# A two-layer attention kernel: opening stage, scores 16 steps ahead, and row maxima moved by SyncE

**Trace summary.** The page is one execution under the profiler, slowest core; times in us unless marked ns, Lnnn a source line. Parts: engine busy times, 40 slices in busy tenths (PEclk is TensorE's granted clock), DMA queues, the critical chain, the costliest instruction groups (busy, mean ns, idle before and its releaser), DMA issues.

```text
span 1564.5 us, 22690 instructions
## 1 busy us (share of the span) xinstructions
PE 1397.0 (89%) x7872; PEld 609.8 (39%) x7872; DVE 1137.0 (73%) x1265; ACT 956.5 (61%) x1089; POOL 751.5 (48%) x524
## 2 busy tenths in 40 slices
PE   3799999999999999989989989988999899899874
PEld 2454444444444445433333333333333333333321
DVE  5687767777777777768777777767887777777781
ACT  2265556555555554546667667666776667677664
POOL 7555555555666564524344434534443543445212
PEclk9999999999999999989999999999999999999898
DMA  6334445555554544343443344344334433433402
GB/s 188 126 115 147 148 148 159 156 156 161 163 151 150 148 147 122 114 131 94 130 118 108 115 132 129 96 125 132 109 116 145 130 103 123 127 96 101 138 25 70
DMA packets 157298, 199.03 MB, mean 127 GB/s; under 512 B 62496, under 2 KB 63904, under 8 KB 157120
## 3 DMA queue, kind: packets, MB, share of 16 engines
q1 hardware_dynamic: 130752, 194.43, 40.6%
q10 hardware_dynamic: 26432, 3.15, 1.4%
HBM read 76.42 MB, written 19.66 MB: 61 GB/s over the span
## 4 chain that ended last, share of the span: by engine, by line
PE 56%; DMA 15%; DVE 9%; ACT 7%; issue 5%; SPq 4%; POOL 1%; ACTq 0%; POOLq 0%; DVEq 0%
PE ctx_bank L809 16%; PE pair L793 16%; PE misc L753 11%; PE pair L776 10%; DMA q_tile<-max_rows 8%; ACT probs L554 6%; DVE row_max L639 4%; DMA resid<-in_x 4%; DVE acc_y L659 4%; SPq L256 2%; PE misc L820 1%; DMA inv_rows<-inv_flat 1%; PE misc L822 1%; ACT v L524 1%; DMA inv_sum<-inv_rows 1%
## 5 line engine op out<-in xcount | busy, mean ns | idle before, releaser
L639 DVE TENSOR_REDUCE row_max<-pair 128x2 f32<-128x1024 f32 x768 | 928.0, 1217 | 272.6 <-PE pair L776 269.1
L554 ACT ACTIVATE probs<-pair 128x1024 f32<-128x1024 f32 x768 | 783.2, 1026 | 540.2 <-PE pair L793 513.5
L793 PE MATMUL pair<-q_tile,k_tile 64*128 64x512 f32 (+1 forms) x1536 | 444.3, 480 | 53.1 <-DMA q_tile<-max_rows 34.8
L776 PE MATMUL pair<-k_tile,q_tile 64*128 64x512 f32 (+1 forms) x1536 | 380.5, 414 | 52.6 <-ACT probs L554 47.4
L809 PE MATMUL ctx_bank<-probs,v 128*32 128x512 f32 x3072 | 416.1, 614 | 4.9 <-ACT ctx_sb L563 3.1
L793 PEld LDWEIGHTS pair<-q_tile,k_tile 64*128 64x128 f32 (+1 forms) x1536 | 179.0, 188 | 492.3 <-issue 293.8
L442 POOL TENSOR_TENSOR ctx_sb<-ctx_sb,inv_sum 128x512 f32<-128x512 f32 x64 | 81.9, 1280 | 422.0 <-DMA inv_sum<-inv_rows 414.7
L776 PEld LDWEIGHTS pair<-k_tile,q_tile 64*128 64x128 f32 (+1 forms) x1536 | 195.4, 191 | 117.4 <-ACT probs L554 80.7
L431 POOL TENSOR_TENSOR acc_y<-probs 128x1024 f32<-128x1024 f32 x64 | 151.2, 2385 | 13.1 <-ACT probs L554 11.4
L440 POOL TENSOR_TENSOR context<-ctx_sb,inv_sum 128x512 f32<-128x512 f32 x32 | 41.1, 1285 | 215.8 <-issue 107.3
L809 PEld LDWEIGHTS ctx_bank<-probs,v 128*32 128x32 f32 x3072 | 61.4, 108 | 138.6 <-issue 131.9
(11 more groups left out here) (64 smaller groups left out, 1036.7 us busy)
## 6 DMA issues: line engine op xcount, KB each, us to landing
q_tile<-hi_q SPq DMA_DIRECT2D x96, 256.0 KB
k_tile<-hi_k SPq DMA_DIRECT2D x96, 256.0 KB
inv_sum<-inv_rows SPq DMA_DIRECT2D x96, 256.0 KB
q_tile<-lo_q SPq DMA_DIRECT2D x48, 256.0 KB
k_tile<-lo_k SPq DMA_DIRECT2D x48, 256.0 KB
x_tile<-in_x SPq DMA_DIRECT2D x16, 512.0 KB, 5.4
mask_b<-in_mask SPq DMA_DIRECT2D x32, 256.0 KB, 5.9
k_tile<-hi_q SPq DMA_DIRECT2D x32, 256.0 KB
```

Source lines behind the costliest of these rows:

```text
L554: act.activation(probs[:, t % RING], pair[t_tenancy(t) % 3][:, :], ACT.Exp, scale=SCALE[layer(m)]).then_inc(exp_done, 1)
L639: dve.tensor_reduce(dst, pair[s_tenancy(t) % 3][:, :], AX.X, ALU.max).then_inc(reduce_done, 1)
L776: done = pe.matmul(bank[:, j], q_tile[rows, par, slot, c * P:(c + 1) * P], k_tile[rows, par, slot], start=True, stop=True)
L793: done = pe.matmul(bank[:, j], k_tile[rows, par, slot, c * P:(c + 1) * P], q_tile[rows, par, slot], start=True, stop=True)
```

**Old kernel.**

| | us |
|---|---|
| median of 3 runs (1565.0 to 1573.5) | 1565.21 |
| profiled execution, its time | 1566.32 |
| span in its profile | 1564.5 |
| PE busy in the span | 1397.0 (89%) |
| DVE busy | 1137.0 (73%) |
| ACT busy | 956.5 (61%) |
| POOL busy | 751.5 (48%) |

**Computes.**

```python
# layer 0: mask is the input cond, one row of 512 for each batch
q = x.T @ Wq0.T                                # heads of 32
logits = (scale * q @ q.T * cmask + (1 - cmask) * NEG) * rmask
x = x + (softmax(logits) @ q @ Wo0.T).T
# layer 1
Q, K, V = Wq1 x, Wk1 x, Wv1 x                  # heads of 16
att = (Q @ K.T * 0.25 + b) * m + (1 - m) * NEG
x = x + softmax(att) @ V
```

**Patch.**

- The opening stage projects, splits and stacks batch 0 alone; the projections of batches 1 and 2 stand between the first scores. `memset`s are spread over DVE and ACT, the mask product of batch 0 is DVE's, and small loads move to ScalarE's queue.
- `scores` runs 16 steps ahead of `scores_t` (14 before). The last maxima of a group are therefore reduced at step 7 and not at step 1.
- The special rows stand at stride 16, 32 or 64 over the whole tile, so one transfer each fills them; half a stack takes 8 transfers in both layers, and the maxima take one transfer in layer 1 (two before).
- SyncE issues store and load of the maxima (ScalarE before). In a group it issues: store of the maxima, parts 0 and 1 of the half stack, spread of the sums, load of the maxima, parts 2 to 7.
- `total`, `read_sums` and `invert` stand one step later.

```diff
-AHEAD = 14
+AHEAD = 16
...
+    def stack_parts(m):
+        if m < B:
+            return (("q", "Q", 0, "hi"), ("q", "Q", 2, "hi"), ("k", "Q", 0, "hi"), ("k", "Q", 1, "hi"),
+                    ("q", "Q", 1, "lo"), ("k", "Q", 2, "lo"))
+        return (("q", "Q", 0, "hi"), ("q", "Q", 1, "lo"), ("q", "Q", 2, "hi"), ("k", "K", 0, "hi"),
+                ("k", "K", 1, "hi"), ("k", "K", 2, "lo"))
...
-            def stack_half(m, half):
+            def stack_part(m, half, i):
                 par = m % 2
-                loaded = stack_loaded[half, par]
                 hs = slice(4 * half, 4 * half + 4)
-                if m >= 2:
+                if i == 0 and m >= 2:
                     sp.wait_ge(t_full, step0(m - 2) + 4 * groups(m - 2) * (half + 1))
-                for tile, kind, order in ((q_tile, "Q", ("hi", "lo", "hi")), (k_tile, "Q" if m < B else "K", ("hi", "hi", "lo"))):
+                if i < 6:
+                    tile, kind, blk, part = stack_parts(m)[i]
                     n = m - B if kind == "K" else m
-                    sp.wait_ge(hi_done[kind], 2 * n + half + 1)
-                    sp.wait_ge(lo_done[kind], 2 * n + half + 1)
-                    buf = part_buffer(kind, m)
-                    for blk, part in enumerate(order):
-                        src = hi[buf] if part == "hi" else lo[buf]
-                        sp.dma_start(tile[blk:P:4, par, hs].rearrange("p s t -> p (s t)").bitcast(F32), src[:, half].bitcast(F32)).then_inc(loaded, 16)
+                    if part == "hi":
+                        sp.wait_ge(hi_done[kind], 2 * n + half + 1)
+                    else:
+                        sp.wait_ge(lo_done[kind], 2 * n + half + 1)
+                    src = (hi if part == "hi" else lo)[part_buffer(kind, m)]
+                    dst = (q_tile if tile == "q" else k_tile)[blk:P:4, par, hs].rearrange("p s t -> p (s t)")
+                    sp.dma_start(dst.bitcast(F32), src[:, half].bitcast(F32)).then_inc(stack_loaded[half, par], 16)
+                else:
+                    tile, edges = (q_tile, q_edges) if i == 6 else (k_tile, k_edges)
+                    if m < B:
+                        dst, src, rows = tile[31:P:32, par, hs], edges[0][m], 4
+                    else:
+                        dst, src, rows = tile[15:P:16, par, hs], edges[1][m - B], 8
+                    sp.dma_start(dst.bitcast(F32), src.unsqueeze(1).broadcast_to([rows, 4, T])).then_inc(stack_loaded[half, par], 16)
+
+            def stack_half(m, half, first=0, last=8):
+                for i in range(first, last):
+                    stack_part(m, half, i)
+
+            def store_max(gg):
+                sp.wait_ge(max_t_done, gg + 1)
+                sp.dma_start(max_rows[gg], max_t[:, :]).then_inc(max_stored, 16)
+
+            def load_max(gg):
+                m, g = batch_of(gg)
+                par = m % 2
+                sp.wait_ge(max_stored, 16 * (gg + 1))
+                if gg > 0:
+                    sp.wait_ge(t_full, 8 * gg - 7)
                 if m < B:
-                    sp.dma_start(q_tile[115:P:4, par, hs].bitcast(F32), q_edges[0, m].unsqueeze(1).broadcast_to([4, 4, T])).then_inc(loaded, 16)
-                    sp.dma_start(k_tile[115:P:4, par, hs].bitcast(F32), k_edges[0, m].unsqueeze(1).broadcast_to([4, 4, T])).then_inc(loaded, 16)
+                    dst = q_tile[63:P:64, par, 4 * g:4 * g + 4]
+                    src = max_rows[gg].rearrange("(b hl jq) c -> hl jq b c", b=4, hl=2)
                 else:
-                    for ab in range(2):
-                        at = slice(64 * ab + 51, 64 * ab + 64, 4)
-                        sp.dma_start(q_tile[at, par, hs].bitcast(F32), q_edges[1, m - B].unsqueeze(1).broadcast_to([4, 4, T])).then_inc(loaded, 16)
-                        sp.dma_start(k_tile[at, par, hs].bitcast(F32), k_edges[1, m - B].unsqueeze(1).broadcast_to([4, 4, T])).then_inc(loaded, 16)
+                    dst = q_tile[31:P:32, par, 2 * g:2 * g + 2]
+                    src = max_rows[gg].rearrange("(b ah pq) c -> ah pq b c", b=4, ah=4)
+                sp.dma_start(dst.bitcast(F32).rearrange("a s (q b c) -> a (s q) b c", b=4, c=32), src).then_inc(max_loaded, 16)
...
             load_mask(0)
-            sp.wait_ge(edges_set, 1)
-            for r in range(2):
-                sp.dma_start(q_edge_sb[0][:, r], mask).then_inc(keep_loaded, 16)
-            sp.dma_start(bias_col[:, 0:1], bias.unsqueeze(0).broadcast_to([B, 1])).then_inc(keep_loaded, 16)
             sp.dma_start(ident[:, :], ident_in).then_inc(ident_loaded, 16)
-            load_x(1)
             for k, w in (("q1", wq1_t), ("k1", wk1_t), ("v1", wv1_t)):
                 sp.dma_start(w_raw[k], w.rearrange("(c p) o -> p c o", p=P)).then_inc(w_loaded[k], 16)
-            sp.dma_start(w_o[:, :], wo0_t.rearrange("(c p) o -> p c o", p=P)).then_inc(wo_loaded, 16)
+            sp.wait_ge(edges_set, 2)
+            sp.wait_ge(keep_loaded, 48)
+            sp.wait_ge(mrow_step, 4)
+            sp.dma_start(q_edges[0], q_edge_sb[0]).then_inc(edges_stored, 16)
+            sp.dma_start(k_edges[0], k_edge_sb[0]).then_inc(edges_stored, 16)
+            load_x(1)
             sp.wait_ge(edges_set, 5)
-            sp.wait_ge(keep_loaded, 48)
-            for l in range(2):
-                sp.wait_ge(mrow_step, 4 + 4 * l)
-                sp.dma_start(q_edges[l], q_edge_sb[l]).then_inc(edges_stored, 16)
-                sp.dma_start(k_edges[l], k_edge_sb[l]).then_inc(edges_stored, 16)
-            sp.wait_ge(edges_stored, 64)
+            sp.wait_ge(mrow_step, 8)
+            for r in range(2):
+                sp.dma_start(q_edges[1][:, 4 * r:4 * r + 4], q_edge_sb[1]).then_inc(edges_stored, 16)
+                sp.dma_start(k_edges[1][:, 4 * r:4 * r + 4], k_edge_sb[1]).then_inc(edges_stored, 16)
             sp.wait_ge(tiles_set, 2)
-            stack_half(0, 0)
+            stack_half(0, 0, 0, 6)
+            sp.wait_ge(edges_stored, 96)
+            stack_half(0, 0, 6, 8)
             load_mask(1)
             stack_half(0, 1)
             load_x(2)
+            sp.dma_start(w_o[:, :], wo0_t.rearrange("(c p) o -> p c o", p=P)).then_inc(wo_loaded, 16)
+            load_mask(2)
+            sp.wait_ge(tiles_odd_set, 2)
             stack_half(1, 0)
-            load_mask(2)
+            store_max(0)
+            load_max(0)
             load_x(3)
...
+                    stack = None
                     if m < B:
                         if g == 0:
-                            stack_half(m + 1, 1)
+                            stack = (m + 1, 1)
+                        elif m < B - 1:
+                            stack = (m + 2, 0)
+                    elif g < 2 and m + 1 < M:
+                        stack = (m + 1, g)
+                    if gg + 1 < 6 * B:
+                        store_max(gg + 1)
+                    if stack:
+                        stack_half(*stack, 0, 2)
+                    if gg >= 1:
+                        spread_sums(gg - 1)
+                    if gg + 1 < 6 * B:
+                        load_max(gg + 1)
+                    if stack:
+                        stack_half(*stack, 2, 8)
+                    if m < B:
+                        if g == 0:
                             if m >= 2:
                                 store_x1(m - 2)
                             if m < B - 2:
                                 load_x(m + 4)
                             elif m == B - 1:
                                 load_x(B + 2)
-                        else:
-                            if m < B - 1:
-                                stack_half(m + 2, 0)
-                            if m >= 1:
-                                load_resid(m - 1)
-                    elif g < 2 and m + 1 < M:
-                        stack_half(m + 1, g)
+                        elif m >= 1:
+                            load_resid(m - 1)
                     if m == B and g == 0:
                         store_x1(B - 2)
                         load_resid(B - 1)
                     if gg >= 1:
-                        spread_sums(gg - 1)
...
-            pool.memset(q_edge_sb[0], 0.0).then_inc(edges_set, 1)
-            pool.memset(q_tile[:].bitcast(F32), 0.0).then_inc(tiles_set, 1)
+            pool.memset(zero[:, :], 0.0).then_inc(zero_set, 1)
+            pool.memset(q_edge_sb[0][:, 1:4:2], 0.0).then_inc(edges_set, 1)
+            pool.memset(k_edge_sb[0][:, 1:4:2], -1.0).then_inc(edges_set, 1)
             split_x(0)
-            pool.memset(q_edge_sb[1][:, 2:4], 0.0).then_inc(edges_set, 1)
-            pool.memset(q_edge_sb[1][:, 0:2], 1.0).then_inc(edges_set, 1)
-            for l in range(2):
-                pool.memset(k_edge_sb[l][:, 2:4], -1.0).then_inc(edges_set, 1)
+            pool.memset(q_edge_sb[1][:, 1:4:2], 0.0).then_inc(edges_set, 1)
+            pool.memset(q_edge_sb[1][:, 0:4:2], 1.0).then_inc(edges_set, 1)
+            pool.memset(k_edge_sb[1][:, 1:4:2], -1.0).then_inc(edges_set, 1)
```

(133 more changed lines are left out.)

**Effect.** Run time went up by 9.5%.

The kernel after takes 1717.46 us (median of 4 runs, 1712.4 to 1724.4), against 1569.34 us before: a ratio of 1.0947, 95% interval 1.0885 to 1.1008. It is slower by 148 us.

A forecast was written before the change was run, and what follows sets the result against it. The prediction took PE to bound the kernel in steady state. From 1565 us it took 45 us for waits and 15 us for the opening, and added 10 us for late stack parts: 1515 us, range 1480 to 1555.

The forecast's parts named there:

- Opening, 15 us saved: Before the first exponential: projecting batch 0 alone moves its start from 70.2 to near 54 us, saving 15 us.
- The wait for the maxima vanishes, 45 us saved: PE at a group's first transposed score: earlier store and load of the maxima end the wait, 45 us saved, mostly layer 1.
- Cost of the new order in layer 0, 10 us: Layer 0: six of eight half-stack parts issued behind the sums land late, about 0.3 us a group, 10 us over 31 groups.
- The way to the other side: Layer 0 stack parts land 3 to 4 us late per group, layer 1 idle only changes cause: about 1630 us; slower, chance 0.09.

**Why the prediction was wrong.**

The main cause of the loss of 148 us is that the new order of issues on SyncE brings the load of the residual in layer 0 too late: it stands behind the sums, the maxima and six parts of a half stack, lands 6.9 us after the projection to which DVE adds it (2.0 us before the change, medians of 15 batches), and PE waits behind DVE. With that load alone moved ahead of the sums, layer 0 fell from 725.9 to 644.4 us, and the ratio from 1.0947 to 1.0523. The rest came from two further late issues: the reciprocal of the sums one step later, and the maxima of layer 1 queued behind the output block (store of an output, load of the next y). With all of it mended, and `total` and the sums copy back too, the kernel took 1501.8 us, 0.9565 of the kernel before, with the new opening, 16 ahead, the stride and the maxima on SyncE in place. The losses were in the order of issues and steps.

- **Opening, 15 us saved: right.** The first exponential starts at 49.1 us in place of 68.1 us, 19 us saved (the prediction read 70.2 us as that start; it was the second).
- **The wait for the maxima vanishes, 45 us saved: the first step that failed.** The prediction looked at when the maxima exist, and took it that SyncE would issue them then. In the third group of a batch of layer 1 SyncE was itself waiting, 6.7 us in the case shown, for an output to land. PE's wait for the maxima stayed at 36.5 us (34.8 before), in fewer and longer waits, 33.4 us of it at the start of fourth groups. With the output block issued behind the maxima, and the residual and the reciprocal of layer 1 mended before, no matmul waited for the maxima again; layer 1 fell by a further 48 us to 831.4 us, 40 us less than before the change. The mechanism was sound, the issue time was not. How much of the 40 us comes from that wait is not separated. The prediction also called this wait the most frequent end of PE's idle time; in front of matmuls the wait for ACT's exponential was larger in the kernel before (total us, times, longest):

```profile
PE pair L776 <- ACT probs L554: 47.4, 76, 0.7
```

- **Cost of the new order in layer 0, 10 us: the step that decided the outcome.** It walked the new list only as far as the parts of the stacks, and found them about in time, as they were (one wait of 0.5 us for them between 150 and 630 us). It did not ask what stood after them. The transfer behind them, the residual, already had DVE waiting 38.2 us in 14 waits in the kernel before, so it had to be looked at. Its new place cost 81 us. The length of the delay decided it: with the residual of the old kernel moved behind the sums and nothing else, the time rose by 11 us only (one run).
- **The matmuls of the sums (`total`), the copy of the sums and their reciprocal one step later: not priced at all.** The reciprocal was worth 37 us in layer 1 and 55 us in layer 0, the latter after the other places were mended, and only together with 16 ahead: with 14 ahead and the reciprocal of layer 0 left late the kernel took 1510.7 us. POOL's wait for the inverse sums was the longest of any compute engine but ACT's in the kernel before, and the prediction does not mention it; POOL's next work (the scaled context, the split of x) was what PE needed. What the steps of `total` and of the sums copy cost by themselves stays open: with both put back layer 0 took 654.7 us, against 645.2 us without, on another chip.
- **The price of a stall** was left at its idle time. In the layer 0 group shown, PE's granted clock was 1.00 ahead of the stall and 0.73 in the 6.3 us behind it, and four matmuls took 3.67 in place of 1.88 us. The Trainium skill, "TensorE: Matmul & The Clock Gate", Part 1, says that an idle TensorE falls back to 1.2 GHz and has to be busy again before it gets 2.4 GHz; the trace agrees, by those numbers, behind 4.3 us idle.
- **The way to the other side** in the prediction, 1630 us through late stacks, had the right place (SyncE's list in layer 0) and the wrong transfer. A chance of 0.09 was too small for a change that reorders 96 groups' issues on one engine, with only one of its transfers checked.

**What to carry to other kernels.**

When transfers move into another engine's list of issues, write out that list with every wait in it, and for each transfer behind the new ones note when it is issued and when its consumer starts; those whose consumer already waits come first. Price the landing and not the issue: a residual issued 2.4 us nearer to its use landed no later here, one behind a list that had stood still for 6 us came 6.9 us late. An idle engine that waits for a DMA may be the mark of a late transfer, and what it does next may be on PE's path. When a wait names one input, look when the others were ready: of the 8.5 us that DVE idled, some 2 us were the projection's. Where a group has several late inputs, mending one shows nothing (1647.5 us with the split of x moved, against 1637.9 us without), so judge a mend by the wait that it removes and the one that takes its place.

**What the runs showed of the hardware.**

TensorE's clock fell behind short stalls: after only 1.94 us idle in front of the output projection, with other short gaps before it, four matmuls took 3.59 us in place of 1.88, and the granted clock was 0.54 over 3.7 us. Behind 2.88 us idle in layer 1 it was 0.50 over 5.7 us. Waits also trade places: POOL's late context cost 8.6 us of PE's time between 150 and 630 us while PE was still held up by the sums copy, and 19.9 us once that was gone, while PE's wait for DVE's reductions rose from 7.7 to 22.4 us, with layer 0 no shorter. A transfer issued later need not land later: the residual took 6.5 us to land right behind the half stack and 4.1 us when issued 2.4 us nearer to its use. And ScalarE as the issuer of the maxima did not make their store land sooner, a median of 5.7 us after its issue against 5.3 us from SyncE; the Trainium skill, "DMA: Bandwidth & Descriptors", section "Issuing engines are not separate DMA queues", says that transfers run on the same 16 DMA engines whichever engine started them, and no run here shows a gain against that.
